# Shared expert reads its rows already turned, from a store made in the second attention

**Trace summary.** How to read it: one execution, slowest core, us unless ns; L and a number is a source line. 1 busy time by engine, 2 the same in 40 slices (tenths; PEclk the granted TensorE clock), 3 DMA queues, 4 the chain that set the end, 5 groups by cost and what they waited for, 6 DMA issues and landing times.

```text
span 1432.5 us, 40448 instructions
## 1 busy us (share of the span) xinstructions
PE 1235.2 (86%) x13472; PEld 1012.0 (71%) x13472; DVE 934.4 (65%) x3883; ACT 747.6 (52%) x2284; POOL 712.6 (50%) x679
## 2 busy tenths in 40 slices
PE   3777787579999938998988989889699999999997
PEld 1565566468999816666665666656599999999996
DVE  6888876545556568999989899986442222222278
ACT  1443343212232338888888888877444444444443
POOL 1034565676666613335656666664643555555400
PEclk9999788699999959999999999999799999999999
DMA  4101111357666410111111111110255777777565
GB/s 140 30 26 36 36 42 40 104 158 204 178 181 186 140 48 14 30 30 38 49 44 47 47 46 47 48 33 29 73 165 161 229 231 227 224 232 223 158 192 166
DMA packets 147652, 155.17 MB, mean 108 GB/s; under 512 B 19719, under 2 KB 120337, under 8 KB 147496
## 3 DMA queue, kind: packets, MB, share of 16 engines
q1 hardware_dynamic: 130088, 119.30, 29.6%
q0 software_dynamic: 17408, 33.87, 6.8%
HBM read 108.47 MB, written 46.70 MB: 108 GB/s over the span
## 4 chain that ended last, share of the span: by engine, by line
PE 55%; DVE 19%; ACT 8%; issue 7%; DVEq 5%; POOL 3%; DMA 1%; SPq 1%; POOLq 0%; ACTq 0%
PE bank L1464 17%; PE bank L1476 14%; PE bank L1628 4%; PE bank L1648 4%; PE bank L1678 3%; PE bank L1642 3%; PE bank L1448 2%; POOL xs L623 2%; DVE X L1173 2%; ACT queriesT L841 1%; PE bank L1660 1%; DVE xn L976 1%; PE bank L1513 1%; POOL ys L635 1%; DVE qk L989 1%
## 5 line engine op out<-in xcount | busy, mean ns | idle before, releaser
L635 POOL DMA_INDIRECT ys<-YT,spot x288 | 283.4, 984 | 217.4 <-DVE YT L1079 139.5
L1464 PE MATMUL bank<-XC,WT 128*128 128x256 f32 x1152 | 275.8, 383 | 2.9 <-DVE XC L1112 2.9
L655 POOL TENSOR_SCALAR_AFFINE_SELECT score<-score 128x2048 f32<-128x2048 f32 x64 | 146.3, 2287 | 204.0 <-DVE xn L1228 154.7
L1464 PEld LDWEIGHTS bank<-XC,WT 128*128 128x128 f32 x1152 | 209.8, 192 | 26.7 <-DVE XC L1112 3.8
L623 POOL DMA_INDIRECT xs<-xn,idx x128 | 123.5, 965 | 166.4 <-DVE idx L357 128.0
L701 ACT ACTIVATE HT<-bank,WT 128x256 f32<-128x256 f32 x288 | 121.0, 471 | 147.7 <-PE bank L1464 146.0
L1079 DVE TENSOR_TENSOR YT<-bank,BT 128x256 f32<-128x256 f32 x144 | 60.5, 420 | 199.3 <-PE bank L1476 199.0
L699 ACT ACTIVATE SG<-bank,WT 128x256 f32<-128x256 f32 x144 | 60.5, 471 | 170.1 <-PE bank L1464 170.1
L669 POOL DMA_INDIRECT xs<-xn,idx x128 | 126.2, 986 | 34.0 <-issue 31.6
L1476 PEld LDWEIGHTS bank<-WT,HT 128*128 128x128 f32 x1152 | 139.9, 192 | 3.7
L1476 PE MATMUL bank<-WT,HT 128*128 128x128 f32 x1152 | 140.2, 275 | 0.0
(11 more groups left out here) (242 smaller groups left out, 2659.0 us busy)
## 6 DMA issues: line engine op xcount, KB each, us to landing
WT<-w_exp SPq DMA_DIRECT2D x72, 514.5 KB, 3.2
XT<-xs SPq DMA_DIRECT2D x144, 130.0 KB, 2.5
WT<-w_exp SPq DMA_DIRECT2D x72, 258.5 KB, 2.7
got<-ys SPq DMA_DIRECT2D x64, 128.0 KB, 2.7
BT<-b_out SPq DMA_DIRECT2D x73, 64.0 KB, 3.5
ys<-YT,spot POOLq DMA_INDIRECT x288, 2.8
X<-x_in SPq DMA_DIRECT2D x8, 512.0 KB, 4.1
xs<-xn,idx POOLq DMA_INDIRECT x256, 2.4
```

The source lines that it names most:

```text
L635: g.indirect_dma_start(ys[n], bass.IndirectOffsetOnAxis(spot[m][:, a_:a_ + 1], 0), YT[m][:, a_, :], None, bounds_check=2 * TOKENS - 1, oob ...
L655: g.affine_select(out=all_scores, in_=all_scores, compare_op=ALU.is_ge, fill=0.0, base=0, pattern=[[0, H], [1, P]], channel_multiplier=-1)\
L1464: last = pe.matmul(hp[:, c, :], own[:, P * cc:P * (cc + 1)], XC[u], start=True, stop=True)
```

**Starting point.**

| what | value |
|---|---|
| median of 3 runs | 1439.39 us (1436.46 to 1439.88) |
| profiled execution, its own time | 1434.32 us |
| its span | 1432.5 us |
| TensorE matmul busy | 1235.2 us, 86% |
| VectorE busy | 934.4 us, 65% |
| ScalarE busy | 747.6 us, 52% |
| loads of `XT` from `xs`, issue to landing | 2.5 us median |
| 1373 to 1392 us of the span: TensorE, VectorE busy | 19.00 us, 17.06 us of 19 |

**Task.**

```python
def _ffn(x, w1, b1, w2, b2):
    h = jax.nn.gelu(x @ w1.T + b1)
    return h @ w2.T + b2
...
x = x + linear_attention(_layernorm(x))          # first layer
x = x + gated_experts_top2(_layernorm(x))
x = x + polynomial_causal_attention(_layernorm(x))   # second layer
xf = _layernorm(x)                               # its rows sum to zero
logits = xf @ router_w.T + router_b
sel_w, sel_idx = jax.lax.top_k(softmax(logits), 2)
x = x + _ffn(xf, shared_w1, shared_b1, shared_w2, shared_b2) \
      + sum(comb[:, e] * _ffn(xf, spec_w1[e], spec_b1[e], spec_w2[e], spec_b2[e]) for e in range(8))
```

**Change tried.** The second attention stores `x2T` (turned) instead of `xn2` to `xs[1]`, one stage later; the copy into `x2T` now waits for the store of the previous tile, and `normalise2` no longer waits for stores. In shared jobs `flip` and `columns` do nothing, and `up` takes the loaded tile itself. Before that, the last row of the shared expert's first matrix is loaded to all partitions (into `score`) and subtracted from it, once, after the last job of the first layer's experts. The load of a shared job's rows into a buffer waits for `up` in place of `columns`. One more routed group is written out of the loop.

```diff
-                with eng.Fori(LEAD[1] + 1, TAIL) as i:
+                with eng.Fori(LEAD[1] + 1, TAIL - 1) as i:
                     run(i)
-                for i in range(TAIL, LAST[1] + 1):
+                for i in range(TAIL - 1, LAST[1] + 1):
                     run(i)
...
+        def turns(n, i, m):
+            return use(i - LEAD[n], m)
...
             def load_rows(n, i, m, row):
                 if isinstance(i, int) and natural(n, i - 1):
-                    sp.wait_ge(s(f"b{n}_cols{m % 2}"), use(i - 1, m) + 1)
+                    sp.wait_ge(s(f"b{n}_h{m % 2}"), 2 * (use(i - 1, m) + 1))
...
+            sp.dma_start(flat(score[:, 0, 0, :, :]), w_exp1[E:E + 1, P - 1, 0:FF].rearrange("a f -> (a f)").partition_broadcast(P))\
+                .then_inc(s("bias_in"), 16)
...
                     def store(i, t):
-                        need(sp, s("a1_ln2"), i, t + 1)
-                        sp.dma_start(xs[1][at(X1_SHARED + SEQ * i + P * t, P), 1:D + 1], xn2[:, slot(i, t), 1:D + 1])\
+                        need(sp, s("a1_x2T"), i, t + 1)
+                        sp.dma_start(xs[1][at(X1_SHARED + SEQ * i + P * t, P), 1:P + 1], x2T[:, :])\
                             .then_inc(s(f"a1_nat{t % 4}"), 16)
                     stage(10, load_got)
-                    stage(-2, store)
+                    stage(-3, store)
...
                 def copy_x2(i, t):
                     need(a, s("a1_t4"), i, t + 1)
+                    done = T * i + t
+                    wait_earlier(a, s(f"a1_nat{(t - 1) % 4}"), 16 * ((done + 3) // 4))
                     copy(x2T[0:P - 1, :], banks[0][0:P - 1, 0:P]).then_inc(s("a1_x2T"), 1)
...
                 def columns(i, m):
                     k, u = use(i, m), m % 2
-                    v.wait_ge(s(f"b{n}_xt{u}"), k + 1)
+                    if natural(n, i):
+                        return
+                    v.wait_ge(s(f"b{n}_xt{u}"), turns(n, i, m) + 1)
...
+                def first_rows():
+                    v.wait_ge(s("bias_in"), 64)
+                    v.tensor_tensor(WS[:, 0:FF], WS[:, 0:FF], flat(score[:, 0, 0, :, :]), ALU.subtract)\
+                        .then_inc(s("setup_done"), 1)
...
                 def normalise2(i, t):
-                    wait_earlier(v, s(f"a1_nat{t % 4}"), 16 * (2 * i + t // 4))
...
                 def flip(i, m):
+                    if natural(n, i):
+                        return
...
                 def up(i, m):
                     k, u = use(i, m), m % 2
-                    pe.wait_ge(s(f"b{n}_cols{u}"), k + 1)
                     if natural(n, i):
-                        pe.wait_ge(s("bias_in"), 48)
+                        pe.wait_ge(s("setup_done"), 4)
+                        pe.wait_ge(s(f"b{n}_x{m}"), 16 * (i + 1))
+                        columns = XT[m][:, :, 1:P + 1]
                     else:
+                        columns = XC[u][:, :]
+                        pe.wait_ge(s(f"b{n}_cols{u}"), turns(n, i, m) + 1)
                         pe.wait_ge(s(f"b{n}_w{m}"), 16 * (1 + n) * (i - LEAD[n] + 1))
...
-                            last = pe.matmul(hp[:, c, :], own[:, P * cc:P * (cc + 1)], XC[u], start=True, stop=True)
+                            last = pe.matmul(hp[:, c, :], own[:, P * cc:P * (cc + 1)], columns, start=True, stop=True)
```

More of the change, by code:

```diff
@@ L570, in _ @@
             load_group(LEAD[1])
-            with sp.Fori(LEAD[1] + 1, TAIL) as i:
+            with sp.Fori(LEAD[1] + 1, TAIL - 1) as i:
                 load_group(i)
+            load_group(TAIL - 1)
             def load_got_pair(p):
@@ L1148, in dve_group @@
                         finish(i, UNROLL - 1)
+                        if n == 0:
+                            first_rows()
                 every_group(v, n, dve_group)
@@ L1442, in flip @@
                 def flip(i, m):
-                    k, u = use(i, m), m % 2
+                    u = m % 2
+                    if natural(n, i):
+                        return
                     pe.wait_ge(s(f"b{n}_x{m}"), 16 * (i + 1))
-                    wait_earlier(pe, s(f"b{n}_cols{u}"), k)
+                    wait_earlier(pe, s(f"b{n}_cols{u}"), turns(n, i, m))
                     for a_ in range(ROWS // P):
```

**After the run.** The edit saved 0.64% of the run time.

| | before | after |
|---|---|---|
| median | 1437.41 us of 14 runs (1432.82 to 1441.92) | 1428.43 us of 14 runs (1419.41 to 1434.83) |
| ratio of the times | | 0.9936, 95% interval 0.9915 to 0.9957 |
| profiled execution, its time and span | 1434.32 us, 1432.5 us | 1432.13 us, 1430.4 us |
| mean granted clock of TensorE in it | 0.946 | 0.939 |
| first addition of a routed result to `X` in the second attention | 507.8 us | 516.0 us |

A forecast was written before the change was run, and what follows sets the result against it. TensorE was taken to pace the shared jobs first, VectorE from about 1367 us. Gains of 3.6, 2.4, 1.0 and 4.7 us made 11.7, less 2 us of costs 9.7: 1429.7 us predicted, range 1424 to 1436.

The forecast's parts named there:

- The early start: Opening of the shared jobs: without the XC copy and turning ahead of it, the first up projection starts about 3.6 us earlier.
- The transposes on TensorE: Shared jobs paced by TensorE: two transposes fewer, 0.22 us a job; 2.4 us in the opening, 1.0 us in the closing jobs.
- the slow first turning: First shared job's transposes on TensorE: 0.43 us, said to be gone before the 0.22 us of each further job is counted.
- The copy on VectorE: Closing jobs from about 1367 us: VectorE's period falls from 3.96 to 3.62 us, TensorE's to 3.51; 4.7 us in about 14 jobs.
- The costs: Attention's x2T copy waiting for the previous store, plus the shared-weight subtraction: 2 us taken off the 11.7 us gain.
- the check of the semaphore: ScalarE's copy into x2T in the attention: checking the store's semaphore may cost 0.02 to 0.05 us in 64 steps, 1 to 3 us.
- The 6.94 us: Second attention: the time in which ScalarE's copy of x2T was said to be on the chain once.
- the 2 us taken off: Allowance for the new costs, subtracted from the 11.7 us to give a gain of about 9.7 us.
- The subtraction on the shared weights: Between the stages, where VectorE waits for transfers anyway: adds under a microsecond.

**Why the prediction was right.**

**Main cause.** The change makes the kernel 9.0 us faster by the medians (ratio 0.9936, 0.9915 to 0.9957), because the 32 shared jobs of the last stage no longer turn and copy what they load. From the eviction of the last routing sums to the end of the span the profiled executions took 405.8 us before and 393.4 us after, 12.4 us less. With the new jobs and the old store the same stretch took 393.8 us and the kernel 0.9914 of its time before (0.9888 to 0.9941), with the new store and the old jobs 406.9 us and 1.0001 (0.9972 to 1.003): the gain is the jobs'.

**The early start.** The prediction said that the first up projection stood behind a copy in VectorE's program, not behind its data, and would start some 3.6 us earlier. It started 0.04 us after the eviction of the sums instead of 3.83 us, 3.8 us less. Held back to its old place by a copy of other numbers, the changed kernel took 4.2 us more to the end.

**The transposes on TensorE.** The prediction gave 0.22 us for each job outside the stretch of VectorE, 3.4 us in 15 to 16 jobs. From the first down projection to the first bias addition of the closing stretch where VectorE takes over, before took 330.2 us (1037.05 to 1367.26) and after 326.7 us (1042.78 to 1369.50): 3.5 us. Another 0.7 us came in the first pair of projections; 0.43 of it is the slow first turning, which the prediction read but left out of its sum.

**The copy on VectorE.** The prediction said 3.62 us a job instead of 3.96 in the closing jobs, with TensorE's 3.51 just under it, 4.7 us in all. The period is 3.62 us, and from that first bias addition to the start of the last addition to `X` before took 62.4 us (1367.26 to 1429.64), after 58.0 us (1369.50 to 1427.50): 4.4 us. With the copy put back alone in the closing jobs the stretch to the end took 4.3 us more, with the transposes put back alone in all shared jobs 5.8 us more. The 5.8 are mostly the opening and the jobs before VectorE's stretch; in that stretch the transposes raise the period only from 3.62 to 3.73 us, because TensorE then sets the pace, while the copy raises it to 3.95.

**The costs.** The weakest step was the place of the cost, not its size. The prediction said that the copy into the single turned tile would find the store of the tile before long landed, and that only the check of the semaphore, 1 to 3 us over 64 steps, would cost. The stores did land in time in the steady part, in 2.1 us by the median, and the steady steps cost nothing: their median was 7.34 us with the turned store alone and in after, 7.35 before. (The 6.94 us that the prediction reckoned with is one short step and not the usual one.) But at the end of the pipeline the steps before were 1.9 to 2.3 us: there three stores of 1.8 to 2.3 us, each waited for, stand in the chain, and the end of the attention took 16.93 us instead of 15.41. With two buffers it was 15.3, with the new jobs and the old store 15.6, with the new store and the old jobs 16.95. That the 2 us taken off came near these 1.5 is luck, since they were reckoned for another cost. The Trainium skill, in "DMA: Bandwidth & Descriptors", section "Anatomy of one DMA", gives a transfer a fixed cost of about 2 us, most of it the confirmation of the write in memory. It measured that on the queue of GpSimd; the 1.8 to 2.3 us of these small stores (64 KB), issued by SyncE, agree with it; how much of them is the confirmation no run here shows. The subtraction on the shared weights left no trace on the chain: from the start of the first layer's last gating to the first addition of the attention it was 9.7 us before and 9.8 after.

**The sum.** 12.4 less 1.5 is 10.9 us by the stretches, 9.7 was forecast, 9.0 is the difference of medians, whose interval reaches from 6.2 to 12.2 us. The profiled executions show only 2.1 us, because the part before the attention took 8.2 us longer in one of them; set against the mean granted clock of each execution the difference comes back. A straight line through time against that clock gives, at 0.943, 1439.3 and 1437.1 us for two sets of the kernel before (16 and 19 executions) and 1426.9 us for after (14 executions), 10.2 to 12.4 us less. The same estimate for the variants, each against the set of the kernel before that ran with it, is 1.4 us more for the store alone, and less by 10.7 for the jobs alone, 10.2 for two buffers, 5.9 with the copy kept, 5.3 with the turning kept and 7.4 with the first projection held back. The lines leave 1 to 2 us of scatter, so they don't fix these numbers, but the order is that of the stretches.

**What stays open.** The six profiled executions of kernels with the new jobs, after among them, all reached the attention's first addition at 514.0 to 516.4 us, the two with the old jobs at 507.3 and 507.8. The code ahead of that point is the same but for one transfer of the last weight row and one subtraction, and the two kernels with the old jobs were also caught in executions among the fastest of their kind (1434.2 and 1434.3 us, where the medians are 1437.9 and 1437.4 to 1441.3). The 8.2 us between the two kernels have two parts: the first layer's first gating began at 277.7 us before and 283.5 after, 5.8 us later, and from there to the last gating it took 220.4 and 222.7 us. The granted clock of the first 280 us was 0.85 before and 0.83 after in these two executions, but over many executions the clocks of the two kernels don't differ: 0.937 to 0.950 in 35 executions of before, 0.936 to 0.950 in 14 of after. If those 8 us were the change's own, its gain would be near 3 us, which the interval rules out; a part of them, up to the 4.7 us between 10.9 and the lower bound of 6.2, isn't ruled out and wasn't isolated. Nor were the load that waits for another semaphore and the group written out of the loop tried alone; the four parts named above (3.8, 0.7, 3.5 and 4.4 us) already add up to the 12.4.

**What to carry to other kernels.**

Ask of each copy not only how long it takes, but behind what it stands in its engine's program: the first copy here took 0.44 us and held the next stage back by 3.8 us. When two engines run within a few per cent of each other, work out the period of each with and without every piece: here taking work off the slower one alone won 0.23 us a job, off the other alone nothing, and off both 0.34. And check a wait for a transfer against the shortest step of a pipeline, which is at its end, not against the steady one.

**What the runs showed of the hardware.**

- One kernel's executions scatter by 9 to 15 us with the granted clock (1419.41 us at 0.950, 1434.83 at 0.937, about 1 us for 0.001). Part of the low clock stands in the first attention, where TensorE has gaps: 0.94 and 0.85 from 40 to 100 us in two executions of the same work. A pair of profiles can't be compared by their spans; the jobs that TensorE paces at a granted clock of 1.00 repeat to 0.01 us (3.73 us before and with the turning kept).
- A moving operand of two blocks of 128 numbers, 520 bytes apart and starting 4 bytes in, is as fast as a dense one of 256: eight of these matmuls take 1.73 us in the chain of after, where they read `XT`, and took the same from `XC` before (at 1359.97 us, also 1.73 us).

```profile
1358.92 1.73 PE bank L1487 x8
```
